# Sum and scaling of the rotary embedding moved from GpSimd to VectorE in a two-part transformer kernel on eight cores

**Profiler page.** The page is one execution under the profiler, slowest core; times in us unless marked ns, Lnnn a source line. Parts: engine busy times, 40 slices in busy tenths (PEclk is TensorE's granted clock), DMA queues, the critical chain, the costliest instruction groups (busy, mean ns, idle before and its releaser), DMA issues.

```text
span 490.7 us, 6342 instructions; the slowest of 8 cores (476.6 to 490.7 us)
## 1 busy us (share of the span) xinstructions
PE 400.6 (82%) x2264; PEld 330.7 (67%) x2264; DVE 309.6 (63%) x641; ACT 204.6 (42%) x492; POOL 156.3 (32%) x116
## 2 busy tenths in 40 slices
PE   1972879678799999989799759698978698979697
PEld 1360558577465668768699759588756588869686
DVE  5999999999843234555756553475775565742724
ACT  2542311012344141356286646335367284754332
POOL 4062339731220015554541000305354350000700
PEclk9975779887668888878788989799999797978899
DMA  6700005000301000300001203011000003000000
GB/s 169 224 1 1 1 5 170 0 0 1 105 25 45 0 0 1 100 1 1 1 3 34 91 5 135 5 60 43 0 1 1 0 7 114 9 6 9 3 33 22
DMA packets 13998, 17.59 MB, mean 36 GB/s; under 512 B 1446, under 2 KB 12432, under 8 KB 13968
## 3 DMA queue, kind: packets, MB, share of 16 engines
q1 hardware_dynamic: 13968, 17.19, 11.5%
HBM read 15.88 MB, written 0.66 MB: 34 GB/s over the span
## 4 chain that ended last, share of the span: by engine, by line
PE 42%; DVE 10%; DMA 8%; ACT 5%; issue 4%; POOL 0%; DVEq 0%
PE qk_ps L1254 8%; DMA XS<-XM 8%; PE d_ps L1278 5%; PE o_ps L1345 5%; PE d_ps L1391 4%; PE d_ps L1321 3%; PE d_ps L1362 3%; PE a_ps L1263 3%; PE a_ps L1285 3%; PE d_ps L1263 2%; PE a_ps L1254 2%; PE a_ps L1333 2%; DVE HT L1701 2%; DVE SM L1628 1%; PE a_ps L1247 1%
## 5 line engine op out<-in xcount | busy, mean ns | idle before, releaser
L1509 POOL TENSOR_TENSOR Rn<-Ssum,Half 128x16 f32<-128x16 f32 (+1 forms) x11 | 30.7, 2794 | 97.1 <-DVE Ssum L1605 97.1
L1254 PE MATMUL qk_ps<-Wqkv,XT 128*128 128x512 f32 x126 | 41.1, 488 | 10.8 <-issue 8.9
L1628 DVE CUSTOM_DVE_ANT_0 SM<-d_ps,Mk 128x256 f32<-128x256 f32 (+1 forms) x80 | 28.0, 406 | 32.1 <-PE d_ps L1321 32.1
L1345 PE MATMUL o_ps<-V,PT 128*128 128x64 f32 x304 | 43.4, 298 | 1.0 <-ACT PT L1406 1.0
L1345 PEld LDWEIGHTS o_ps<-V,PT 128*128 128x128 f32 x304 | 41.7, 216 | 2.3 <-ACT PT L1406 1.1
L1254 PEld LDWEIGHTS qk_ps<-Wqkv,XT 128*128 128x128 f32 x126 | 29.7, 242 | 19.0 <-issue 12.4
L1440 ACT ACTIVATE SM<-SM,Nb 128x256 f32<-128x256 f32 (+1 forms) x80 | 38.7, 492 | 6.2 <-DVE Nb L1628 6.2
L1519 POOL TENSOR_TENSOR Rd<-Ve,Half 128x1 f32<-128x1 f32 x10 | 5.5, 552 | 101.4 <-DVE Ve L1683 101.4
L1406 ACT ACTIVATE PT<-a_ps 128x512 f32<-128x512 f32 (+1 forms) x40 | 21.2, 583 | 34.3 <-PE a_ps L1333 34.3
L1263 PE MATMUL d_ps<-ZT,W 128*128 128x384 f32 (+3 forms) x144 | 27.8, 351 | 7.7 <-DVEq L1704 7.7
L1263 PEld LDWEIGHTS d_ps<-ZT,W 128*128 128x128 f32 (+1 forms) x144 | 24.8, 205 | 10.0 <-DVEq L1704 8.7
(11 more groups left out here) (202 smaller groups left out, 938.3 us busy)
## 6 DMA issues: line engine op xcount, KB each, us to landing
Stage<-wqkv SPq DMA_DIRECT2D x2, 1536.0 KB, 7.9
Stage<-w SPq DMA_DIRECT2D x2, 1364.0 KB, 6.9
Stage<-w SPq DMA_DIRECT2D x2, 640.0 KB
m_X<-x SPq DMA_DIRECT2D x8, 128.0 KB, 3.6
MixerMlp<-state_in SPq DMA_DIRECT2D x1, 1024.0 KB, 9.7
MixerMlp<-state_out_t SPq DMA_DIRECT2D x1, 1024.0 KB, 12.1
MixerMlp<-up_wt SPq DMA_DIRECT2D x1, 1024.0 KB, 7.4
MixerMlp<-down_wt SPq DMA_DIRECT2D x1, 1024.0 KB, 10.0
```

The source lines that it names most:

```text
L1254: last = nc.tensor.matmul(bank, lhs[x][c], Wqkv[y][:, c, part * INNER:(part + 1) * INNER], start=(c == 0 and (x, y) == HIGH_LOW[0]), stop= ...
L1345: last = nc.tensor.matmul(o_ps[:, cols], PT[:, u, i, blk, :], V[:, (w - 1 + blk) % 4, cols], start=(blk == blocks(layer, w)[0]), stop=(blk ...
L1509: nc.gpsimd.tensor_tensor(Rn[:, heads(w)], Ssum[:, heads(w)], Half[:, heads(w)], ALU.pow).then_inc(rn_done, 1)
L1628: last = nc.vector.tensor_tensor_reduce(SM[:, two(w), u, i, k, :], bank[:, i, k, :], mask[:, k, :], -QK_SCALE, -MASKED * 100, ALU.add, ALU ...
```

**Timings so far.**

| | before |
|---|---|
| median of 3 runs | 491.97 us |
| the profiled execution, its own time | 492.51 us |
| span of its slowest core | 490.7 us |
| TensorE matmul busy | 400.6 us (82%) |
| VectorE busy | 309.6 us (63%) |
| ScalarE busy | 204.6 us (42%) |
| GpSimd busy | 156.3 us (32%) |
| GpSimd power L1509, 11 times | 30.7 us |
| GpSimd sum L1513, 11 times | 24.9 us |
| GpSimd product L1516, 11 times | 21.9 us |
| granted TensorE clock, 200 to 225 us | 0.77 |

**Task.**

```python
q = l2norm(q) * qs
k = l2norm(k) * ksc
...
q = q * cos * scale + rotate_half(q) * sin * scale
k = k * cos / scale + rotate_half(k) * sin / scale
...
sim = jnp.einsum('bhwid,bhwjd->bhwij', bq, bk)
```

**Modification.** VectorE adds `T2` to `QKr` and multiplies by `Rn` in its own step, right behind the terms; GpSimd's step keeps the power alone. VectorE's wait for GpSimd's sum of the window before goes.

```diff
@@ gpsimd, step "rot"
                         nc.gpsimd.tensor_tensor(Rn[:, heads(w)], Ssum[:, heads(w)], Half[:, heads(w)], ALU.pow).then_inc(rn_done, 1)
-                        q = QKr[:, two(w)].rearrange("p a h d -> p (a h) d")[:, heads(w), :]
-
-                        pool.wait_ge(rot_terms, 2 * qwin(layer, w) + 2)
-                        nc.gpsimd.tensor_tensor(q, q, T2.rearrange("p a h d -> p (a h) d")[:, heads(w), :], ALU.add).then_inc(qkr_sum, 1)
-                        pool.wait_ge(qkr_sum, qwin(layer, w) + 1)
-                        pool.wait_ge(rn_done, qwin(layer, w) + 1)
-                        nc.gpsimd.tensor_tensor(q, q, bcast(Rn[:, heads(w)], 1, DH), ALU.mult).then_inc(qk_rot, 1)
@@ vector, step "rot"
-                        if qwin(layer, w):
-
-                            dve.wait_ge(qkr_sum, qwin(layer, w))
                         nc.vector.tensor_tensor(T2[:, a, :, lo], qk[:, a, :, hi], bcast(sin[:, w + 1, a, lo], 1, HEADS), ALU.mult)
...
                         dve.sem_inc(qk_read, 1)
+                        q = QKr[:, two(w)].rearrange("p a h d -> p (a h) d")[:, h, :]
+                        nc.vector.tensor_tensor(q, q, T2.rearrange("p a h d -> p (a h) d")[:, h, :], ALU.add).then_inc(qkr_sum, 1)
+                        dve.wait_ge(qkr_sum, qwin(layer, w) + 1)
+                        dve.wait_ge(rn_done, qwin(layer, w) + 1)
+                        nc.vector.tensor_tensor(q, q, bcast(Rn[:, h], 1, DH), ALU.mult).then_inc(qk_rot, 1)
```

**Effect.** Run time went up by 2.8%.

The changed kernel takes 503.36 us (median of four runs, 502.95 to 504.63), the kernel before beside it 490.21 us: a ratio of 1.0284, 95% interval 1.0182 to 1.0386. It is 13 us slower, where 6 us were forecast.

What follows compares the result with a forecast made beforehand. TensorE, in program order, was taken to wait for VectorE's input split behind the rotary terms. 8 + 2.4 - 2 = 8.4 us later, taken as 6 us for slack and clock: predicted 498 us, range 490.5 to 504 us.

Steps and rivals of the forecast that it cites:

- The direction and the place: Attention windows: work moves onto VectorE, whose order sets when TensorE goes on; slower by over 1% given chance 0.58.
- the last one of the sum: TensorE in the attention windows: existing slack and a granted clock, 0.77, that may rise with gaps cut 8.4 to 6 us.
- The new passes: VectorE, each window: two added 128x1024 passes of 1.23 us each, 2.45 us a window, about 26 us in all.
- The gaps ahead of the projections: TensorE starts some 2.3 us later twice in layer 0, once in layer 1, about 1 us before layer 1: 8 us.
- The normalization: Fourth window of each layer: output's normalization ends 2.45 us later, past the transposes; about 1.2 us, twice, 2.4 us.
- What was given back: VectorE's Wo and input splits shrink to 1.2 and 0.4 us without GpSimd; a projection comes 1 us earlier, twice: 2 us.
- what is added: Attention layers: delays of 8 us ahead of projections and 2.4 us at the output's normalization, before anything given back.

**Why the prediction was wrong.**

The direction and the place were right: the kernel became slower, and because VectorE takes its instructions in order. On two cores of like clock, one from each kernel, the changed kernel needs 6.45 and 4.30 us more than the one before from window 1 to window 4 of the two attention layers, and the two spans differ by 10.5 us.

**The main cause is where the two passes stand in VectorE's order, not how much work they are.** Behind the rotary terms they hold back by 2.45 us the split of the next input, for which TensorE's next projection waits, and the normalization of the attention's output, for which its transposes wait. With the same two passes moved behind that split and half a masking step, where VectorE waits for TensorE anyway, the kernel took 481.9 us instead of 503.4 us; the kernel before took 491.4 us beside it.

**The step that failed is the last one of the sum:** the forecast added 8.4 us of delay and then took it down, "TensorE's granted clock ... may rise with the gaps; I take 6 us". The clock did rise in parts, on the core traced to 1.00 from 233 to 240 us where 0.81 had been granted in the kernel before; but with the two gaps that grew most, to 3.98 and 2.93 us, it fell to 0.50, the level of 1.2 GHz, just where the 12 products of the next projection run. After 2.93 us of idle time they took 4.89 us at 0.58, where after 0.35 us of idle time they had taken 3.41 us at 0.81; the projections behind these two gaps took 4.38 us or more on all eight cores. In the changed kernel with extra products in TensorE's idle time, and VectorE's order untouched, the projections kept 0.81, took 3.44 us, and the kernel took 497.4 us. So the clock cost 6 to 8 us net, and 4 to 6 us are left for the waits, near the 6 us of the forecast. A term that the forecast had with the wrong sign accounts for the difference between 6 and 13 us.

The Trainium skill, in "TensorE: Matmul & The Clock Gate", section "Part 1: The HAM clock gate", says that idling sends the array back to half clock and that activity releases it again. The trace agrees on the projection at 0.50 behind 3.98 us of idle time; by that rule the forecast's clock term would have been a loss.

**The new passes** were forecast at 1.23 us each and took 1.225 us.

**The gaps ahead of the projections** were forecast 2.3 us longer, three times, with 1 us more at the start of layer 1, 8 us together. In layer 0 they grew by 2.85 us (from 1.13 to 3.98) and 2.58 us (from 0.35 to 2.93), in layer 1 by 2.40 us (from 0.70 to 3.10), and the idle time at the start of layer 1 by 0.86 us (from 1.99 to 2.85): 8.7 us together.

**The normalization** of the attention's output was forecast to hold up TensorE's transposes once a layer, for 1.2 us. They waited four times, 8.1 us in sum, up to 2.66 us. As a wait this was more than forecast, but TensorE came to it earlier: counted from the start of the rotary step, the transposes of layer 0's fourth window began after 7.97 us instead of 6.76 us, 1.2 us later. From that window on the two cores compared show no further loss, so how much of it reaches the end is not settled.

**What was given back**, by VectorE's splits that GpSimd no longer stretches, was forecast as 1 us for the third projection of each layer, and VectorE's part of that came: from the start of the rotary step to that projection 9.16 and 9.17 us instead of 10.28 us. The splits went back to 1.22 and 0.42 us. But in layer 0 the projection itself was 0.74 us longer at 0.50 on the core traced (on another core of like clock it ran at 1.00). With both passes left out altogether, on either engine, the kernel took 477.7 us: on GpSimd, off TensorE's path, they had cost 13.6 us. About 9 us of that stand at the third projections: without the passes they follow without idle time and take 3.42 and 3.05 us, instead of 2.13 us of waiting and 4.72 us in layer 0 and 3.79 us and 5.27 us in layer 1. There, too, the wait for a stretched split and a slow projection behind it add up. Against that kernel the passes on VectorE cost 25.6 us. The forecast had 10.4 us for what is added and 2 us for what is given back: both were far too small, and it was luck that their errors cancelled in part.

**What to carry to other kernels.**

Ask not only which engine has room for a piece of work but what stands behind it in that engine's program order: here the same 2.45 us a window cost 26 us right behind the terms and 4 us a few instructions later, where the engine would have idled. A wait put ahead of TensorE's densest work can cost the wait and the clock behind it, as here (4 to 6 us and 6 to 8 us); count both, and look at the granted clock of the very products that follow, not at the mean of the stretch. An engine off the critical path may still be expensive when it lengthens another engine's passes, and leaving its work out once prices that, here at 13.6 us.

**What the runs showed of the hardware.**

- VectorE's Wo split and GpSimd's passes held each other up almost completely. In the kernel before, GpSimd's sum ended at 236.64 us and VectorE's Wo split, begun at 234.70 us, ended at 237.72 us, 1.08 us later; alone it takes 1.22 us. GpSimd's product, begun meanwhile, took 2.76 us instead of the 1.90 us of other windows. The Trainium skill, in "SBUF — State Buffer", section "SBUF: two separate sides", says that the two engines take a shared pair of ports for a whole instruction and the other blocks, for VectorE passes with two SBUF inputs among others. The trace agrees: the split and the passes have two SBUF inputs each, and with both GpSimd passes gone the Wo split took 1.22 us.

```profile
234.28 2.36 POOL L1513 TENSOR_TENSOR QKr<-QKr,Stage 128x1024 f32<-128x1024 f32 x1
```

- The idle time right ahead of a projection did not by itself decide its clock. In the kernel before, core 7 ran one at a mean granted clock of 0.59 behind 1.13 us (4.72 us) and one at 0.81 behind 0.35 us (3.41 us); core 3 ran the same two the other way round, at 0.81 behind 1.14 us (3.41 us) and at 0.59 behind 0.34 us (4.71 us). The idle times of the changed kernel, 3.98 us and 2.20 to 2.93 us, were followed by a slow projection on all eight cores (4.38 us or more); with the sum alone moved, three cores took 3.01 to 3.04 us behind 2.7 us.
- Extra products, whose results are thrown away, made the changed kernel 6 us faster.
